# Bias rows of the weight fold as two rows spread by transfers, and VectorE's order in the last head

## The diff under test

In the fold the two bias columns become two weight columns of the same matmuls: 12 matmuls for each head in place of 24, with a result of two rows. VectorE copies the two rows to `value_bias[0:2]`. After the last head it adds the four bskip rows, SyncE stores the five rows to DRAM and loads them back, broadcast to 125 partitions, one row for `lin_bias` and four rows (1 MB in all) for `value_bias`. VectorE adds the first to `lin_bias` in front of the hidden rows; the stage ends when the others have landed. In the last head of attention VectorE does `normalize(g - 1)` before `route(g - 2)`; before it was the other way round. The declarations of tiles and semaphores, and the passing of the DRAM tensor, are left out of the diff here.

```diff
@@ -704,6 +704,9 @@
         bias_pair = b.sb("f_bias_pair", [P, 2, 2, HC], F32R)
         bias_now = b.sb("f_bias_now", [P, 2, 2, DC], F32R)
         product_row = b.sb("f_product_row", [P, D])
+        skip_bias = product_row[0:TOK, :]
+        bias_rows = value_bias[0:2, :, :]
+        bias_total = product_row[0:2, :]
         bias_dots = b.sb("f_bias_dots", [P, HEADS])
         shift_col = b.sb("f_shift_col", [P, DC, HEADS])
         shift_pair = b.sb("f_shift_pair", [P, DC, 2, HEADS], F32R)
@@ -776,11 +783,20 @@
             for i in range(2):
                 sp.wait_ge(stored[i], 32)
                 folded.load(sp, i, 0)
+            sp.wait_ge(head_rows_read, HEADS + 1)
+            sp.wait_ge(bias_total_ready, 1)
+            sp.dma_start(bias_dram[0:HEADS, :].unsqueeze(0), bias_rows[0:1, :, :]).then_inc(bias_stored, 16)
+            sp.dma_start(bias_dram[HEADS:HEADS + 1, :], product_row[1:2, :]).then_inc(bias_stored, 16)
+            sp.wait_ge(bias_stored, 32)
+            sp.dma_start(skip_bias, bias_dram[HEADS:HEADS + 1, :].to_broadcast([TOK, D])).then_inc(skip_bias_loaded, 16)
+            sp.dma_start(value_bias[:, :, :], bias_dram[0:HEADS, :].unsqueeze(0).to_broadcast([TOK, HEADS, D])
+                         ).then_inc(value_bias_loaded, 16)
             for t in range(NT):
                 sp.wait_ge(row_read, t + 1)
                 sp.dma_start(hidden[TOK * t:TOK * (t + 1), :], hidden_row[t % 2]).then_inc(row_stored[t % 2], 16)
             for i in range(2):
                 sp.wait_ge(row_stored[i], 16 * NT // 2)
+            sp.wait_ge(value_bias_loaded, 16)
 
         @block.scalar
         def _(act):
@@ -897,11 +912,14 @@
                     ins = dve.tensor_tensor(lin[1][:, c, :], lin_raw[:, c, :], lin[0][:, c, :].bitcast(F32), ALU.subtract)
                 ins.then_inc(lin_ready, 1)
 
-                dve.wait_ge(head_rows, 2 * h + 1)
-                dve.tensor_copy(value_bias[:, bass.ds(h, 1), :].rearrange("p o n -> p (o n)"), row_bank[0][0:TOK, :]
+                dve.wait_ge(head_rows, h + 1)
+                dve.tensor_copy(bias_rows[:, bass.ds(h, 1), :].rearrange("p o n -> p (o n)"), row_bank[0][0:2, :]
                                 ).then_inc(head_rows_read, 1)
-                dve.wait_ge(head_rows, 2 * h + 2)
-                dve.tensor_tensor(lin_bias[:, :], row_bank[1][0:TOK, :], lin_bias[:, :], ALU.add).then_inc(head_rows_read, 1)
+                if last:
+                    dve.wait_ge(head_rows_read, HEADS + 1)
+                    link(dve.tensor_tensor(bias_total, bias_rows[:, 0, :], bias_rows[:, 1, :], ALU.add))
+                    link(dve.tensor_tensor(bias_total, bias_total, bias_rows[:, 2, :], ALU.add))
+                    dve.tensor_tensor(bias_total, bias_total, bias_rows[:, 3, :], ALU.add).then_inc(bias_total_ready, 1)
                 if not last:
                     for u in range(DC):
                         turn_part(0, u, 16 * h + 16)
@@ -931,7 +949,9 @@
             link(dve.tensor_copy(shift_pair[:, :, 0, :], shift_col[:, :, :]))
             dve.tensor_tensor(shift_pair[:, :, 1, :], shift_col[:, :, :], shift_pair[:, :, 0, :].bitcast(F32),
                               ALU.subtract).then_inc(shift_pair_ready, 1)
-            dve.wait_ge(head_rows_read, 2 * HEADS + 1)
+            dve.wait_ge(lin_bias_loaded, 16)
+            dve.wait_ge(skip_bias_loaded, 16)
+            link(dve.tensor_tensor(lin_bias[:, :], skip_bias, lin_bias[:, :], ALU.add))
             for t in range(NT):
                 dve.wait_ge(rows_done, t + 1)
                 if t >= 2:
@@ -985,13 +1005,12 @@
                 pe.wait_ge(lin_ready, h + 1)
                 pe.wait_ge(now_ready, h + 1)
 
-                for i in range(2):
-                    pe.wait_ge(head_rows_read, 2 * h + i)
-                    for j in range(DC):
-                        for n, (x, y) in enumerate(PARTS):
-                            ins = pe.matmul(row_bank[i][0:TOK, :], bias_now[:, i, x, j:j + 1].to_broadcast([P, TOK]),
-                                            lin[y][:, j, :], start=(j == 0 and n == 0), stop=(j == DC - 1 and n == 2))
-                    ins.then_inc(head_rows, 1)
+                pe.wait_ge(head_rows_read, h + 1)
+                for j in range(DC):
+                    for n, (x, y) in enumerate(PARTS):
+                        ins = pe.matmul(row_bank[0][0:2, :], bias_now[:, :, x, j], lin[y][:, j, :],
+                                        start=(j == 0 and n == 0), stop=(j == DC - 1 and n == 2))
+                ins.then_inc(head_rows, 1)
                 pe.wait_ge(turn_ready, 16 * h + 16)
                 if not last:
                     pe.wait_ge(raw_loaded[0], 16 * h + 32)
@@ -1760,9 +1779,9 @@
                 if last and not final:
                     value_split(h + 2)
                 if final and g:
+                    join.normalize(dve, g - 1)
                     if g >= 2:
                         join.route(dve, g - 2, banks.rank)
-                    join.normalize(dve, g - 1)
                 if final:
                     dve.wait_ge(join.hold_loaded[g % 2], 16 * (g // 2) + 16)
                     add(0, bank_a)
@@ -2587,6 +2606,7 @@
 
     counts = nc.dram_tensor("counts_dram", (NW * WIN, N), U16, kind="Internal").ap()
     hidden = nc.dram_tensor("hidden_dram", (N, D), F32, kind="Internal").ap()
+    bias_dram = nc.dram_tensor("bias_rows_dram", (HEADS + 1, D), F32, kind="Internal").ap()
     base = nc.dram_tensor("base_dram", (N, D), F32, kind="Internal").ap()
     mixed = nc.dram_tensor("mixed_dram", (N, D), F32, kind="Internal").ap()
     slots_in = nc.dram_tensor("slots_in_dram", (SLOTS + TOPK * N + TOPK * NT * SPARE, ROW), F32, kind="Internal").ap()
```

More of the change, by code:

```diff
@@ L684, in load_first, with stage_fold @@
         self.load_bias_row(sp, 0)
-def stage_fold(nc, inputs, folded, ident, xnT, fold_bias, row_shift, value_bias, hidden):
+def stage_fold(nc, inputs, folded, ident, xnT, fold_bias, row_shift, value_bias, bias_dram, hidden):
     HC = HEADS * DC
@@ L737, in stage_fold @@
         head_rows_read = b.sem("f_head_rows_read")
+        bias_total_ready = b.sem("f_bias_total_ready")
+        bias_stored = b.sem("f_bias_stored")
+        skip_bias_loaded = b.sem("f_skip_bias_loaded")
+        value_bias_loaded = b.sem("f_value_bias_loaded")
         shift_pair_ready = b.sem("f_shift_pair_ready")
@@ L847, in _ @@
             dve.wait_ge(pair_ready, 1)
-            dve.wait_ge(lin_bias_loaded, 16)
             dve.sem_inc(head_rows_read, 1)
@@ L876, in head_inputs @@
             def head_inputs(h):
-                dve.wait_ge(head_rows_read, 2 * h + 1)
+                dve.wait_ge(head_rows_read, h + 1)
                 dve.tensor_copy(bias_now[:, :, :, :], bias_pair[:, :, :, bass.ds(h * DC, DC)].bitcast(F32)
@@ L1016, in _ @@
             pe.wait_ge(shift_pair_ready, 1)
-            pe.wait_ge(head_rows_read, 2 * HEADS + 1)
+            pe.wait_ge(head_rows_read, HEADS + 1)
             for m, shift_rows_bank in enumerate((*row_bank, bias_bank)):
@@ L2621, in gps_layer @@
                 graph.close()
-                stage_fold(nc, fold_inputs, folded, ident, xnT, fold_bias, row_shift, value_bias, hidden)
+                stage_fold(nc, fold_inputs, folded, ident, xnT, fold_bias, row_shift, value_bias, bias_dram, hidden)
             late = nodes.enter_context(ExitStack())
```

## The computation

```python
xn = layernorm(x)                                   # 1250 x 512
q, k, v = xn @ Wq + bq, xn @ Wk + bk, xn @ Wv + bv   # 4 heads of 512
attn    = softmax over the edges of a target of (q[dst] . k[src]) / sqrt(512)
x_attn  = sum over edges(attn * v[src]) + xn @ Wskip + bskip
h       = x_attn @ Wlin + blin + x_attn[:, :512]
x1      = x + gamma * layernorm(h) + beta + mix(xn)
y       = x1 + experts(layernorm(x1))               # the 2 best of 32, at most 98 rows each
```

## The kernel as it stood

| what | value |
|---|---|
| time, median of 3 runs | 1793.64 us (1789.53 to 1796.53) |
| the profiled execution: its time, its span | 1791.42 us, 1789.7 us |
| TensorE busy, share of the span | 1613.0 us, 90% |
| VectorE, ScalarE, GpSimd busy | 1003.2, 579.8, 186.7 us |
| mean granted TensorE clock, share of full | 0.955 |
| granted clock, 528.5 to 534.0 us (bias rows of the fold's last head) | 1.00 |
| granted clock, 1380 to 1390 us (third group of the last head) | 0.66 |
| matmuls of 418 columns with 8 weight columns, at full clock (from 562 us) | 0.19 us from start to start |
| waits of TensorE from 385 to 560 us | one, 2.5 us, in front of L1022 |
| VectorE reads the first and the last of the ten hidden rows (L939) | at 569.6 and 594.6 us |
| gap of VectorE in front of the pick of the experts (L1299, 1436.7 us) | 6.33 us |
| TensorE busy, 1505 to 1780 us (experts) | 237.8 of 275 us, DMA share 0.94 |

### Profiler output for the unedited kernel

How to read it: one execution, slowest core, us unless ns; L and a number is a source line. 1 busy time by engine, 2 the same in 40 slices (tenths; PEclk the granted TensorE clock), 3 DMA queues, 4 the chain that set the end, 5 groups by cost and what they waited for, 6 DMA issues and landing times. The chain is left out here.

```text
span 1789.7 us, 25597 instructions
## 1 busy us (share of the span) xinstructions
PE 1613.0 (90%) x8890; PEld 1341.6 (75%) x8890; DVE 1003.2 (56%) x2210; ACT 579.8 (32%) x1008; POOL 186.7 (10%) x182
## 2 busy tenths in 40 slices
PE   4899789889999899999999999999998883899994
PEld 3777544468886689988899889888888872788883
DVE  7236699955552454554455545445567765455553
ACT  3222377733331221122122212212233331455552
POOL 0800000000000254300000000000101112122221
PEclk8989899989999999999999999999999996899997
DMA  5600320044431423211111111111111217799996
GB/s 159 212 0 25 122 72 23 23 154 161 163 125 46 137 78 99 90 61 49 37 52 47 54 52 44 44 38 46 52 43 54 69 59 263 253 332 328 335 332 204
DMA packets 98691, 202.97 MB, mean 113 GB/s; under 512 B 5869, under 2 KB 8685, under 8 KB 97861
## 3 DMA queue, kind: packets, MB, share of 16 engines
q1 hardware_dynamic: 76974, 155.65, 25.9%
q0 software_dynamic: 8256, 19.89, 4.7%
q10 hardware_dynamic: 13399, 26.64, 4.3%
HBM read 148.94 MB, written 53.21 MB: 113 GB/s over the span
## 5 line engine op out<-in xcount | busy, mean ns | idle before, releaser
L1616 ACT ACTIVATE a_score<-a_score,a_shift 125x1254 f32<-125x1254 f32 x40 | 53.8, 1345 | 301.6 <-DVE a_shift L1710 301.6
L610 PE MATMUL c_acc<-c_src_hot,c_dst_hot 125*128 125x313 bf16 x756 | 128.6, 307 | 21.9 <-DVE c_src_hot L552 16.1
L2485 DVE TENSOR_TENSOR e_down_lo<-e_weights,e_down_hi 128x512 fp32r<-128x512 f32 x128 | 79.9, 685 | 83.8 <-ACT e_down_hi L2432 83.7
L610 PEld LDWEIGHTS c_acc<-c_src_hot,c_dst_hot 125*128 125x128 bf16 x756 | 62.4, 106 | 85.2 <-DVE c_src_hot L552 59.3
L2549 PEld LDWEIGHTS e_mid_bank<-e_rows_t,e_weights 128*128 128x128 f32 x1024 | 121.9, 196 | 3.7 <-ACT e_rows_t L2415 0.2
L2549 PE MATMUL e_mid_bank<-e_rows_t,e_weights 128*128 128x98 f32 x1024 | 121.5, 278 | 0.0
L552 DVE TENSOR_SCALAR c_src_hot<-g_side_no,g_col 125x625 bf16<-125x625 f16 x315 | 103.3, 380 | 0.0
L1814 PE MATMUL a_bank_c<-xnT_hi,a_query_w_hi 128*128 (+1 forms) x320 | 93.6, 293 | 8.6 <-DVE a_query_w_lo L1676 8.6
L1814 PE MATMUL a_bank_c<-xnT_lo,a_query_w_hi 128*128 (+1 forms) x320 | 91.6, 286 | 0.0
L1814 PE MATMUL a_bank_c<-xnT_hi,a_query_w_lo 128*128 (+1 forms) x320 | 91.4, 286 | 0.0
L1855 PE MATMUL a_bank_a<-a_value_hi,a_prob_t_hi 125*125 125x512 f32 x200 | 81.2, 406 | 0.0
(11 more groups left out here) (406 smaller groups left out, 3984.1 us busy)
## 6 DMA issues: line engine op xcount, KB each, us to landing
e_weights<-in_L_ffn_W SPq DMA_DIRECT2D x64, 1024.0 KB, 14.5
a_count<-counts_dram SPq DMA_DIRECT2D x40, 305.2 KB
a_hold<-hidden_dram ACTq DMA_DIRECT2D x18, 500.0 KB
hidden_dram<-a_hold ACTq DMA_DIRECT2D x15, 500.0 KB
slots_in_dram<-m_zero_rows SPq DMA_DIRECT2D x1, 6296.5 KB
e_rows<-slots_in_dram SPq DMA_DIRECT2D x32, 196.8 KB
f_query_raw<-in_L_gnn_Wq SPq DMA_DIRECT2D x4, 1024.0 KB
f_key_raw<-in_L_gnn_Wk SPq DMA_DIRECT2D x4, 1024.0 KB, 7.8
```

What stands on the lines that cost most here:

```text
L610: ins = pe.matmul(acc[w % 2][:, i, 0:cols.stop - cols.start], dst_hot[:, ring, :, k], src_hot[:, ring, k, cols], start=opens and k == 0, s ...
L1616: act.activation(score[t][:, :], score[t][:, :], ACT.Exp, bias=shift[:, t:t + 1], scale=SCALE).then_inc(exp_done, 1)
L2485: ins = dve.tensor_tensor(down_t[k % 2][1][:, c, :], down[k][:, c, :], down_t[k % 2][0][:, c, :].bitcast(F32), ALU.subtract)
```

## On the chip

New time over old: 0.9944, so faster.

| | before | after |
|---|---|---|
| median of 7 runs, taken side by side | 1793.64 us (1784.66 to 1796.53) | 1779.83 us (1771.87 to 1788.57) |
| ratio after to before | | 0.9944, 95% interval 0.9925 to 0.9963 |
| profiled execution: its time, its span | 1791.42, 1789.7 us | 1785.29, 1783.6 us |
| TensorE, VectorE busy | 1613.0, 1003.2 us | 1602.9, 1004.3 us |
| mean granted TensorE clock | 0.955 | 0.952 |

The kernel became 0.56% faster, some 10 us (0.0056 x 1793.64; by the interval 7 to 13 us), where 23 us were forecast. The ratio compares runs taken side by side; the two medians alone lie 13.8 us apart. The profiled execution after is one of the slower of its seven, so its span shows only 6 us; the two traces are therefore compared stretch by stretch, each from a fixed instruction.

What follows compares the result with a forecast made beforehand. TensorE was taken to set the pace in the fold, and to idle in the last head until VectorE wrote the normalised rows. 11.1 + 12.2 = 23.3 us, so 1770 us; range 1763 to 1780 us.

Steps and rivals of the forecast that it cites:

- The fold, forecast 11.1 us: Bias rows of the fold: one set of 12 matmuls left out for each of four heads, 4 x 2.77 = 11.1 us.
- The new stores and loads: Fold's end: sums, store and loads begin near 532 us, first needed at 569.6 us, so they should be hidden.
- The 1 MB load, feared as a way to lose all: Fold's end: if its repeated DRAM row reads served one after another took over 60 us, the time would be about 1797 us.
- The rows' waits: Last head, groups three to five: normalised rows ready 4.6 us earlier, so TensorE gains 4.6 + 4.6 + 3.0 = 12.2 us.
- The bonus by the clock: Last head: shorter waits may keep TensorE's clock up (0.66 from 1380 to 1390 us), a microsecond or two, outside the sum.
- The step that failed: Last head: the older group's places run during TensorE's work, ahead of a VectorE gap of 6 us, and cost nothing.
- A second step that failed: After the last head: the tail and the experts only start earlier, their own transfers with them; no cost in the sum.
- the 12.2 us forecast: Last head: TensorE's total gain from normalised rows that are ready 4.6 us earlier, 12.2 us.

## Afterwards

### Why the prediction was half right

**The main cause.** The whole change gave about 10 us (ratio 0.9944, 0.9925 to 0.9963) and not 23, because the new order in the last head gave nothing: with that order alone the kernel took 1792.8 us, ratio 1.0006 (0.9987 to 1.0025). TensorE no longer waited for the normalised rows, but VectorE then waited 7.3 and 7.5 us for the edge counts of the fourth and the fifth group, and TensorE for VectorE. SyncE requests those counts behind a store that waits for `route` (the older group's places), the very work that the change moved back. With the request put ahead of that store, nothing else different, the whole change took 1761.76 us, ratio 0.9841 (0.9796 to 0.9887); the same edit to the kernel before gave 0.9983 (0.9961 to 1.0005). The median, 1779.83 us, still fell just inside the forecast range of 1763 to 1780 us; that was luck, since one of the two parts gave nothing.

**The fold, forecast 11.1 us: right.** The prediction took four sets of 12 matmuls at 2.77 us. The stretch from the bias rows to the hidden rows shrank from 176.5 to 165.5 us, 11.0 us, within 0.1 us in all three traces of kernels with the two-row products. With the fold's part alone the kernel took 1778.92 us, ratio 0.9939 (0.9912 to 0.9966). The new stores and loads were hidden, as forecast: the four requests stood in SyncE's queue from 524.6 to 528.3 us, the sum with the first of them was made by VectorE at 545.8 us, and the first hidden row needed it at 557.2 us. The 1 MB load, feared as a way to lose all, did no harm that shows.

**A small loss at the fold's end.** From the first bias weight load to the first value row (the first that reads `value_bias`) the whole change took 604.0 - 388.5 = 215.5 us, the kernel before 223.3 us: only 7.8 us of the 11.0 were left there. In this trace VectorE waited 13.6 us in six places for the stores of the hidden rows, before 2.5 us in one. But with the fold alone, and with the counts requested first, the same stretch took 212.6 us, 10.7 us less than before, at the same code in the fold. So two of three traces of the new fold lack this loss. Its cause stays open: with the fold alone VectorE waited for those stores too, 8.6 us in four places, and lost nothing.

**The rows' waits, forecast to fall by 4.6, 4.6 and 3.0 us: right.** They went from 5.1, 5.0 and 3.0 us to 0.3 us or less. The bonus by the clock, which the prediction put at a microsecond or two and left out of its sum, is there too. The stretches of the granted clock, before (columns: stretch and its length, busy time and count of PE, PEld, DVE, ACT, POOL, then granted clock, DMA share, GB/s):

```profile
1378.00:1382.00 4.00, 0.67 (x3) 0.19 (x2) 3.56 (x12) 0.72 (x2) 2.40 (x3) 0.85 0.17 48
1382.00:1386.00 4.00, 2.22 (x10) 2.15 (x11) 2.88 (x7) 1.26 (x3) 2.40 (x4) 0.50 0.79 224
1386.00:1390.00 4.00, 4.00 (x17) 3.13 (x15) 0.00 (x0) 1.66 (x2) 0.00 (x0) 0.79 0.45 170
```

and after:

```profile
1374.00:1378.00 4.00, 4.00 (x27) 3.55 (x26) 3.49 (x11) 0.08 (x1) 2.43 (x3) 1.00 0.17 46
1378.00:1382.00 4.00, 4.00 (x23) 3.37 (x22) 3.14 (x14) 1.69 (x3) 2.14 (x4) 1.00 0.83 227
1382.00:1386.00 4.00, 4.00 (x23) 3.88 (x22) 0.39 (x1) 0.00 (x0) 0.00 (x0) 1.00 0.45 163
```

Before, the 5.1 us wait let the granted clock fall to 0.50, the 1.2 GHz level; after, TensorE is busy throughout and it stays at 2.4 GHz. The eight transposes behind the wait took 1.90 us before and 1.05 us after. The Trainium skill, "TensorE: Matmul & The Clock Gate", section "Part 1: The HAM clock gate", says that an idle TensorE falls back to half rate; the trace agrees. So the third group's end came 6.5 us sooner (from 1396.85 to 1382.4 us is 14.5 us, of which 8.0 us were there when the last head's first transposes began), and not 4.6 us.

**The step that failed.** The prediction said that the places of the older group "then run while TensorE transposes and multiplies, ahead of a VectorE gap of 6 us, and cost nothing". For VectorE's own time that holds: its gap ahead of the pick of the experts shrank from 6.3 to 0.4 us and took the places up. But the prediction looked only at who waits for VectorE on TensorE's side. `route` also releases SyncE's store, and the counts are requested behind that store. Two things ate a margin that the prediction did not look at:

- Before, the counts were requested at 1379.76 us and first used at 1396.85 us: 17.1 us.
- The group ended 6.5 us sooner, so they were wanted sooner.
- `route` came behind 3.95 us of `normalize`, so they were requested later within the group: the request was only 1379.76 - 1375.74 = 4.0 us earlier while the group began 8.0 us earlier.
- That leaves 17.1 - 6.5 - 4.0 = 6.6 us. The first of the two transfers, for which the mask waits, landed 1389.66 - 1375.74 = 13.9 us after its request. The difference is 7.3 us, VectorE's wait of 7.27 us.

Lateness alone does not make that wait. The 13.9 us were taken beside the older group's store and scatters; where such a load ran alone, its traffic ended some 4 us after the request, and 6.6 us might have been enough for it. Putting the request first took away both, and no run tells them apart.

TensorE passed the waits on: it stood idle for 6.1 and 6.3 us, its granted clock then fell to 0.5 to 0.6, and the two parts of the last head behind them took some 9 and 7 us longer than with the counts in time. That used up what the three shorter waits had given.

**A second step that failed.** The prediction said that the tail and the experts "only start earlier". With the new order the part that ends in the tail took 3.1 us more (23.5 us, before 20.4 us), and TensorE's wait there for the last group's rows was 13.6 us in place of 10.4 us. It is so in all three traces with the new order, with the counts early or not, and in none of the other three. VectorE stood idle for 3.3 to 3.5 us at the start of the tail, until 11.6 to 11.7 us after SyncE's request of the store that waits for `route`; with the old order it was 0.3 us. So the tail seems to start only when that store or the scatters beside it are done, and in the new order they come late; no run tests this. From the first to the last transposes of normalised rows the last head took 159.6 us after and 156.4 us before: the count waits left the first three parts even (134.6 and 134.5 us), and the tail added the 3.1 us.

**Once the counts came in time, the sum came out, in part by luck.** With the request first the same stretch took 143.6 us, 12.8 us less than before, against the 12.2 us forecast. The shorter waits are 12.4 us of it (4.8, 4.6 and 3.0 us), as forecast. But two terms that the sum had at nothing almost cancel: the rest of the second and third parts, where the clock no longer fell, gave some 3.5 us, and the tail took 3.1 us back. Added to the fold's 11.0 us the stretch gives 23.8 us, close to the 23.3 us forecast; the measured ratio of that kernel (0.9841) stands for 28.5 us, and 23.8 us lie within its interval (20.2 to 36.5 us).

**The way feared.** A loss through the 1 MB load was the strongest way named to the other side; the 1797 us given for it were worked out from no row. The waiting transfer was another one, already there, in another stage.

### What to carry to other kernels

When a piece of work is moved behind another on one engine, list all that it releases, the stores and the loads queued behind those stores too, not only the matmuls. An in-order queue of transfers makes a load wait for whatever the store ahead of it waits for; put a load whose buffer is already free ahead of a store that waits for late work (here that brought the ratio from 0.9944 to 0.9841). And a wait of zero in the trace before says nothing of the margin behind it: take the time from the request to the first use, and compare it with how long the transfer takes amid the traffic that it will meet, and with how much the change will shorten. Look at the end of the stage too: work moved back on one engine can hold up what follows.

### What the runs showed of the hardware

- Transfers share their way. The first of the two counts loads, 305 KB each, landed 13.9 us after its request when it was requested 0.3 us behind a 500 KB store, with scatters and the 500 KB load of the next hidden rows in the same 14 us; the 16 DMA engines were then 0.50 busy on average at 158 GB/s (0.83 at 227 GB/s in the busiest 4 us), so its landing was slow though the engines were not full throughout. The Trainium skill, "DMA: Bandwidth & Descriptors", section "Issuing engines are not separate DMA queues", says that transfers of all issuing engines run on the same 16 DMA engines and interleave, which agrees with a long landing beside the others. Alone, in the kernel with the counts requested first, the traffic of each load was all but over 4.1 to 4.3 us after its request.
- Two weight columns cost a matmul of 512 columns nothing: the fold's stretch fell by 11.0 us for 48 matmuls left out (0.23 us each), the full pace of those with 125 columns. The weight loads themselves fell from 186 to 83 ns; they overlap the matmuls, and the pace of those did not change.
- A wait of TensorE can cost more than its length when the granted clock falls with it: its waits of 6.1 and 6.3 us came with parts that were some 9 and 7 us longer. The first wait ended at 1401.0 us, and the granted clock was 0.61 from 1399 to 1403 us and 0.53 in the 4 us of full work behind it.
- Equal code ahead of the fold began the first bias rows anywhere from 382.7 to 389.9 us in six traces. That is 7.2 us, against the 10 us that the whole change gave, and the reason to compare stretches and not spans.
